# When ScalarE and VectorE split the MLP's weights: in the last four steps of the attentions, or in the second to fifth

### Which function is being tuned?

```python
ln_out = layernorm(hidden_states, ln1_s, ln1_b)
q, k, v = jnp.split(ln_out @ w_qkv + b_qkv, 3, axis=-1)
ctx = merge_heads(attention(split_heads(q), split_heads(k), split_heads(v), ltor_mask))
x = hidden_states + ctx @ w_ao + b_ao
q = layernorm(x, ln2_s, ln2_b) @ w_q + b_q
k, v = jnp.split(encoder_states @ w_kv + b_kv, 2, axis=-1)
ctx = merge_heads(attention(split_heads(q), split_heads(k), split_heads(v), cross_mask))
x = x + ctx @ w_co + b_co
ln_out = layernorm(x, ln3_s, ln3_b)
return x + gelu(ln_out @ w1 + b1) @ w2 + b2      # w1 is 256x1024, w2 1024x256
```

### Which lines change?

Each of the four pieces of the MLP's weights (two of w1, scaled, and two of w2; 128x1024 each) is split by one ScalarE instruction and one VectorE instruction behind a step of the attentions. These were steps 16 to 19 and are now steps 1 to 4. ScalarE's wait for the loads moves from step 16 to step 1. The instructions are the same ones, in the same number; TensorE's, GpSimd's and SyncE's programs are not touched.

```diff
@@ ScalarE, after(i)
             if i == 0:
                 split(3, 7)
-            if i == NP:
+            if i == 1:
                 act.wait_ge(w_mlp.loaded, 16 * len(w_mlp.loads))
-            if NP <= i < NP + 4:
-                raw, hi, _, scale = w_mlp.pieces[i - NP]
+            if 1 <= i < 5:
+                raw, hi, _, scale = w_mlp.pieces[i - 1]
                 split_high(nc, raw, hi, scale).then_inc(w_mlp.high, 1)
@@ VectorE, after(i)
             if i == 0:
                 split(3, 7)
-            if NP <= i < NP + 4:
-                raw, hi, lo, scale = w_mlp.pieces[i - NP]
-                dve.wait_ge(w_mlp.high, i - NP + 1)
+            if 1 <= i < 5:
+                raw, hi, lo, scale = w_mlp.pieces[i - 1]
+                dve.wait_ge(w_mlp.high, i)
                 split_low(nc, raw, hi, lo, scale).then_inc(w_mlp.low, 1)
```

### Where does the old version spend its time?

One profiled execution on the slowest core, in us unless ns is written; L12 is line 12 of the kernel. 1 busy time (PEld: TensorE's weight loads), 2 busy tenths in 40 slices (PEclk: granted clock), 3 DMA queues, 4 the chain that ended last, 5 costly groups with the idle time before them and its releaser, 6 DMA issues. The chain is left out here.

```text
span 887.7 us, 29905 instructions
## 1 busy us (share of the span) xinstructions
PE 816.5 (92%) x11580; PEld 717.8 (81%) x11580; DVE 590.7 (67%) x1267; ACT 492.5 (55%) x1067; POOL 344.1 (39%) x442
## 2 busy tenths in 40 slices
PE   4899999999999999999975899999999987669998
PEld 3588888888888888888865788888888886569997
DVE  2677777777777777777335688888888854445552
ACT  2355555555555555555414477777777764344552
POOL 3223333442424344342233366656656642210111
PEclk9999999999999999999965799999999985569999
DMA  7111111001111100100030000000000000000001
GB/s 184 38 33 33 33 32 33 15 20 33 33 33 32 33 17 18 33 9 9 8 109 1 7 17 10 9 13 7 9 13 7 16 9 3 1 1 20 18 24 36
DMA packets 31726, 22.42 MB, mean 25 GB/s; under 512 B 13776, under 2 KB 30800, under 8 KB 31632
## 3 DMA queue, kind: packets, MB, share of 16 engines
q1 hardware_dynamic: 28992, 20.51, 8.0%
q10 hardware_dynamic: 2640, 0.53, 0.3%
HBM read 18.67 MB, written 2.10 MB: 23 GB/s over the span
## 5 line engine op out<-in xcount | busy, mean ns | idle before, releaser
L414 DVE TENSOR_REDUCE nmax<-banks 128x4 f32<-128x1024 f32 x128 | 156.5, 1223 | 64.1 <-PE banks L532 64.0
L329 ACT ACTIVATE pt<-banks 128x1024 f32<-128x1024 f32 x128 | 131.1, 1024 | 114.6 <-PE banks L573 114.6
L589 PE MATMUL banks<-vw,pt 128*64 128x65 f32 x4096 | 147.6, 225 | 0.0
L589 PEld LDWEIGHTS banks<-vw,pt 128*64 128x64 f32 x4096 | 129.8, 138 | 17.2 <-ACT pt L329 0.2
L567 PE MATMUL banks<-qh,ch 64*128 64x256 f32 x512 | 91.8, 330 | 0.5 <-ACT pt L329 0.2
L567 PEld LDWEIGHTS banks<-qh,ch 64*128 64x128 f32 x512 | 53.9, 185 | 34.0 <-issue 30.8
L573 PE MATMUL banks<-nm,first_row 64*128 64x256 f32 x512 | 78.7, 279 | 0.0
L571 PE MATMUL banks<-ql,ch 64*128 64x256 f32 x512 | 78.6, 279 | 0.0
L569 PE MATMUL banks<-qh,cl 64*128 64x256 f32 x512 | 78.5, 279 | 0.0
L315 ACT ACTIVATE qh<-banks,qbias 128x512 fp32r<-128x512 f32 x64 | 44.0, 688 | 58.8 <-PE banks L520 58.8
L230 POOL TENSOR_TENSOR rstd<-veps,neghalf 128x2 f32<-128x2 f32 x16 | 11.2, 702 | 151.5 <-DVE veps L398 151.5
(11 more groups left out here) (241 smaller groups left out, 2359.3 us busy)
## 6 DMA issues: line engine op xcount, KB each, us to landing
xd<-in_x SPq DMA_DIRECT2D x32, 128.0 KB, 2.7
cd<-in_ctx SPq DMA_DIRECT2D x32, 128.0 KB, 2.7
xp<-in_x SPq DMA_DIRECT2D x16, 128.0 KB, 2.1
ctx_tokens<-in_ctx SPq DMA_DIRECT2D x16, 128.0 KB, 2.0
w_raw<-in_L_xattn_w SPq DMA_DIRECT2D x2, 1024.0 KB, 7.4
out<-mlp_result SPq DMA_DIRECT2D x8, 256.0 KB, 2.1
nm<-nmaxt SPq DMA_DIRECT2D x64, 4.0 KB
w_qkv_raw<-in_L_xattn_w_qkv SPq DMA_DIRECT2D x1, 768.0 KB, 4.7
```

The costliest lines, as they stand in the source:

```text
L329: nc.scalar.activation(pt[:, slot:slot + 2].rearrange("p e t q -> p e (t q)"), T, ACT.Exp).then_inc(s_exp, 1)
L414: nc.vector.tensor_reduce(out=nmax[:, n, :, j], in_=M.rearrange("p e (t k) -> p e t k", t=QT), op=ALU.max, axis=AX.X, negate=True).then_in ...
L589: last = mm(Y[d % 2][half * 64:half * 64 + 64, at:at + C0 + 1], pt[:, d % 2 * 2 + e, kt, queries:queries + 64], vw[:, p.par, n, kt, 2 * j ...
```

### What were the times without the change?

| | before |
|---|---|
| time, median of 3 (lowest to highest) | 884.21 us (884.15 to 884.38) |
| the profiled execution: time, span | 889.41 us, 887.7 us |
| busy in the span: TensorE, VectorE, ScalarE, GpSimd | 92%, 67%, 55%, 39% |

### What was expected?

TensorE was taken as busy nearly all the time in full steps, its short gaps waits for VectorE. Cost 9.4 us less gain 3.0 us gave 890.6 us; with about 1 us for the clock, 891.5 us, range 887 to 896.

### Faster or slower?

New time over old: 1.0161, so slower.

| | before | after |
|---|---|---|
| time, median (lowest to highest) | 884.3 us (884.15 to 885.78, 4 runs) | 898.79 us (897.42 to 900.51, 4 runs) |
| ratio after / before, 95% interval | | 1.0161 (1.0137 to 1.0185) |
| the profiled execution: time, span | 889.41, 887.7 us | 897.42, 895.7 us |

The change makes the kernel 14.5 us slower, with an interval of 12 to 16 us.

A forecast was written before the change was run, and what follows sets the result against it.

The forecast's parts named there:

- a split at the end of a full step holds back the whole pipeline: Ends of full steps: VectorE has little slack, 13.9 us of 16 busy about step 4, so delaying it delays everything.
- the length of the stalls: Behind steps 2, 3 and 4: VectorE goes on 4.0, 2.7 and 2.7 us later, a cost of 9.4 us.
- the split behind step 1 is free: Behind step 1: VectorE and ScalarE have gaps and TensorE at the lower clock is the slow one; cost 0.
- the last four steps gain 3.0 us: Steps 16 to 19: 1.8 us gone behind step 16, 1.22 us behind 19, nothing counted for 17 and 18.
- the clock adds "about 1 us in all": Steps that ran at the full clock: matmuls slow down after TensorE's new stalls, adding about 1 us in all.

### Why the prediction had the direction right and the size wrong

The main cause: three of the four moved splits now stall VectorE in steps in which the whole pipeline waits for it. The stalls cost 8.9 us, TensorE's clock falls to 1.2 GHz in the waits that they cause and costs 9.2 us more, and the last steps give back 2.65 us. That is 15.4 us from the traces; measured were 14.5 us (898.79 against 884.3 us, ratio 1.0161, 1.0137 to 1.0185). The rest lies outside these stretches: the trace of the kernel after was already 1.5 us ahead of the one before in step 2, 1.1 us of it before any moved instruction had run, won 0.4 us more in steps 6 to 16, and lost 0.9 us in the MLP. Forecast were 891.5 us, with a range up to 896.

- **That a split at the end of a full step holds back the whole pipeline, and the length of the stalls: right.** Forecast were stalls of 4.0, 2.7 and 2.7 us behind steps 2, 3 and 4; the trace shows 3.8, 2.55 and 2.55. The 0.2 us too many in the first came from pricing its low part at the 1.47 us that it took in step 16, where a GpSimd instruction had begun before it; here it took 1.28 us. VectorE stands idle for 2.50 and twice 1.32 us until ScalarE, which ends a step later, has written the high part, and then needs 1.28 or 1.23 us for the low part. Almost nothing was recovered later: the kernel after was 16.6 us behind the kernel before at the end of step 5 and still 16.3 us in step 16. In a full step of 16 us TensorE is busy for 15 and VectorE for 13.7 us.
- **That the split behind step 1 is free: right.** There TensorE worked at the lower clock, and VectorE had gaps. With that piece alone moved, the stretch from step 1 to step 2 took 17.46 us against 17.65 before, though VectorE stood 3.8 us for the split, and the kernel took 884.05 us (ratio 0.9975, 0.9945 to 1.0006), which is no slower. Five of its ten executions took 882.0 us or less, below each of the 25 of the kernel before.
- **That the last four steps gain 3.0 us: right, as far as two traces show it.** They are 2.65 us shorter (38.9 in place of 41.5 us), which is all but 0.3 us of the forecast. Step 16 gives 1.8 us (from its write of tokens to cross_yl 5.5 us in place of 7.3), and the end of step 19 gives 1.1 us (from the last write of tokens to the MLP's first instruction 0.9 us in place of 2.0). The pieces behind steps 17 and 18 gained nothing that the trace shows. But a kernel with the same early splits, in which TensorE's waits were filled with extra matmuls, took 41.0 us there, with 4.53 us for 32 small matmuls that took 3.73 us in both of these traces: the clock of the last steps differs between executions by about as much as the gain.
- **That the clock adds "about 1 us in all": wrong, and this is the step that failed.** It was 9.2 us: 4.6 in step 3 (granted clock 0.70), 2.3 in step 4 (0.84) and 2.3 in step 5. That is 8.2 us more than forecast, and the forecast as a whole was 7.3 us short. The row was there: in step 16 of the kernel before, behind a wait of 2.43 us, a matmul took 0.58 in place of 0.38 us. The 1 us was not worked out from any row; it fits a few such matmuls behind each wait, not a stretch that stays at the lower level. The level stayed low for about 13.5 us in step 3 and 6.7 us each in steps 4 and 5. The same trace had the price of such a stretch: a granted clock of 0.81 over 18 us about step 16, which is 6.8 us at the half clock, and so up to 3.4 us lost (an estimate); three of them come to 10 us. With the 9.2 us the sum would have been 884.2 + 9.4 - 3.0 + 9.2 = 899.8 us.

That it is the clock, and not the stalls putting the pipeline out of step, was tested by filling TensorE's waits with 66 matmuls whose results nobody reads. VectorE's stalls stayed (2.50 and 1.34 us of idle time, then 1.28 and 1.23), the granted clock stayed at 1.00, steps 3 and 4 were longer than before by 2.5 and 2.6 us only, step 5 by nothing, and the kernel took 891.64 us (ratio 1.0064, 1.0040 to 1.0087): extra work for TensorE brought the median down from 898.79 us by 7.2 us. The Trainium skill, in "TensorE: Matmul & The Clock Gate", section "What's actually happening", says that the throttled state is the default and that activity releases it. The traces here agree: the level of 1.2 GHz came in each of the three waits, and didn't come when they held matmuls.

With the high parts written a step ahead, so that VectorE's stalls shrank to 1.85, 1.85 and 1.93 us, the kernel still took 892.37 us. Its three steps were 57.1 us long against 47.3 before, 3.8 us of it stalls, which leaves 6.0 us for the clock.

The clock cost 4.6 us in step 3 and half of that in the next two, and its lower level lasted twice as long there (about 13.5 against 6.7 us). What stays open is why it did. The wait ahead of step 3's loss is the longest (3.27 us), but no run varied one wait alone.

### What carries over to other kernels?

Before work is moved into the fill of a software pipeline, look at each step that it goes to: here the first one had room (TensorE at the lower clock, VectorE with gaps), and the three behind it had none. A low part that waits for a high part on another engine stalls for both, and more so where that engine ends its step later. And where TensorE runs at the full clock with waits of tenths of a microsecond, a new wait of 1.4 to 3.3 us is to be priced by the stretch of slower matmuls that can follow it: here it doubled the cost.

### What was not expected of the hardware?

- The lower clock came behind waits as short as 1.35 and 1.72 us. With the high parts ahead, the steps that follow had a granted clock of 0.76 and 0.91; waits of 0.85 us in the fill before left it at 1.00. But the length of one wait doesn't settle it: behind the wait of 1.35 us TensorE worked for 1.9 us at the full clock, without a further wait, before the level fell. Behind one of 2.12 us in the same trace it did so for 1.1 us, and behind one of 2.29 us in the last steps of the kernel after the matmul took 0.39 us, as at the full clock:

```profile
752.51 0.39 PE L1178 MATMUL banks<-w_co_high,cross_yh 128*128 128x256 f32 x1 [2.29 <-DVE cross_yl L1094]
```

- In the last steps the same 32 small matmuls took 6.99 us in one execution of the unchanged kernel (granted clock 0.50) and 3.73 us in another (1.00), and the spans were 887.7 and 881.2 us. Which level of the clock the drain gets differs between executions, and this spreads the times of one kernel by more than the 3 us gained there.
- A low part, alone, takes 1.23 to 1.28 us, but 1.93 us where GpSimd's mask addition had begun 0.43 us ahead of it, twice in the kernel with the high parts a step ahead. It ends both times 1.08 us after GpSimd (510.54 and 531.38 us), nearly as if it had stood still until then. The third one of that kernel is alike (2.00 us, begun 0.34 us behind GpSimd, ended 1.07 us after it), and so is the 1.47 us one in step 16 of the kernel before (begun at 735.45 us, GpSimd's instruction from 734.57 to 735.84, end 1.08 us after that). The Trainium skill's page "SBUF — State Buffer", section "Who interferes with whom", says that a VectorE instruction with two inputs in SBUF contends with a GpSimd instruction that reads SBUF, that the shared ports are an exclusive lock, and that the order of issue decides which of the two blocks. These pairs agree with it. ScalarE's high part, before the low one, had kept the two apart in the changed kernel.
